# Heads and experts of a transformer block as one stage: how the softmax sums are inverted and spread, and what runs between

## The edit

The two functions become one, without a barrier between. The spreading matmuls, the 0/1 matrix and VectorE's and ScalarE's scaling and splitting of the head outputs are gone. Each chunk's sums are inverted on VectorE, written to memory and read back with every row repeated on 32 partitions into a part of `acc` (`SPREAD_IN`); GpSimd multiplies and splits. Chunks 0 and 1 are handled among heads 9 to 14. The layer norm's scaling moves from VectorE to ScalarE, the eps is ScalarE's bias, and the first expert's tiles are placed between turns and logits. The raw output weights of an expert (`oraw`) have one buffer where they had two, and the first expert's products write `y` instead of adding to a zeroed one.

```diff
 # SyncE
+                def spread(c):
+                    sp.wait_ge(inv_ready, c + 1)
+                    if c >= 1:
+                        sp.wait_ge(o_split, B * c)
+                    at = slice(c * HC * NT, (c + 1) * HC * NT)
+                    sp.dma_start(inv_rows[at], inv_all[at]).then_inc(inv_out, 16)
+                    sp.wait_ge(inv_out, 16 * (c + 1))
+                    for j in range(HC):
+                        h = c * HC + j
+                        row = inv_rows[h * NT:(h + 1) * NT].rearrange("(a t) r -> a (t r)", a=1)
+                        sp.dma_start(oT[j * DK:(j + 1) * DK, SPREAD_IN[c]], row.to_broadcast([DK, B * S])).then_inc(spread_in, 16)
+
                 for h in range(NH):
                     load(h)
+                    if h == 11:
+                        spread(0)
+                for c in range(1, DC - 1):
+                    spread(c)
+                sp.wait_ge(pv_ready, NS)
+                spread(DC - 1)
...
+                        sp.wait_ge(split[1 - j], r * 4 + 4 * j)
+                        apart(sp, T["waited"])
+                        sp.dma_start(oraw[:], io["op"][e]).then_inc(raw_in[j], 16)
 # GpSimd
+                def normalise(c, b):
+                    pool.wait_ge(o_copied, 4 * c + 3 + b)
+                    pool.wait_ge(spread_in, 16 * HC * (c + 1))
+                    link(pool.tensor_tensor(oT[:, c, side(b)], oT[:, c, side(b)], oT[:, SPREAD_IN[c], side(b)], ALU.mult))
+                    link(pool.tensor_copy(oThi[:, c, side(b)], oT[:, c, side(b)]))
+                    pool.tensor_tensor(oTlo[:, c, side(b)], oT[:, c, side(b)], oThi[:, c, side(b)].bitcast(F32),
+                                       ALU.subtract).then_inc(o_split, 1)
 
                 max_rows(0)
                 for k in range(1, NH + 3):
                     if k < NH:
                         max_rows(k)
                     if k >= 3:
-                        sums((k - 3) // B, (k - 3) % B)
-                for half in sums_in:
-                    pool.wait_ge(half, 16 * NH * B // 2)
+                        sums(k - 3)
+                    if k in (9, 10, 13, 14):
+                        normalise((k - 9) // 4, (k - 9) % 4)
+                    if k >= NH + 1:
+                        normalise(2, k - NH - 1)
+                normalise(3, 0)
+                normalise(3, 1)
 # TensorE, in the heads
                     units(0)
                     rows(0)
+                    units(1)
+                    rows(1)
                     if k + 1 < NH:
                         turn_max(k + 1)
-                    units(1)
-                    rows(1)
                     values(0, 1)
                     rows(2)
                     units(2)
                     rows(3)
+                    values(2, 3)
+                    rows(4)
                     units(3)
-                    rows(4)
-                    values(2, 3)
                     rows(5)
 # TensorE, after them (EARLY = 6)
+                for t in range(EARLY):
+                    if OUT[t] == COLSQ:
+                        pe.wait_ge(colsq_copied, 2)
+                    output(t, range(DC - 1))
+                for t in range(EARLY):
+                    output(t, (DC - 1,))
+                pe.wait_ge(sim_split, 2)
+                output(6, range(DC))
+                pe.wait_ge(o_copied, NS)
+                pe.wait_ge(l_copied, NS)
+                turn(0)
+                output(7, range(DC))
+                turn(1)
+                pe.wait_ge(x2_ready, 3)
+                logits(0)
+                pe.wait_ge(x2_ready, 4)
+                expert(1, 0)
+                turn(2)
...
+                pe.wait_ge(x2_ready, 8)
+                expert(1, 4)
+                logits(7).then_inc(logits_ready, 1)
+                pe.wait_ge(lo_ready, NT)
+                expert(1, 5)
+                expert(1, 6)
+                pe.wait_ge(logits_read, 1)
+                for n in range(7, U):
+                    expert(1, n)
 # ScalarE
+                def normed3(t):
+                    act.wait_ge(scale3_ready, t + 1)
+                    act.activation(xn3[:, t], x[:, t], ACT.Identity, bias=shift3[:, t:t + 1], scale=rstd[:, t:t + 1]).then_inc(xn3_ready, 1)
 # VectorE
+                def invert(c):
+                    at = slice(c * HC * NT, (c + 1) * HC * NT)
+                    for half in sums_in:
+                        dve.wait_ge(half, 32 * B * (c + 1))
+                    dve.reciprocal(inv_all[at], sums_all[at]).then_inc(inv_ready, 1)
...
                     for t in range(2, NT):
                         row_max(h, t)
+                        if t == 2 and h in (9, 13):
+                            invert((h - 9) // 4)
                 max_low(NH - 1)
+                invert(2)
+                invert(3)
```

More of the change, by code:

```diff
@@ L790, in latents_heads @@
     LOADS = 3 * 16
+    NS = NH // 2 * B
+    Q3 = 3 * H
+    U = 2 * NT
+    SPREAD_IN = (3, 0, 1, 2)
+    OUT = (0, 1, 2, 3, 4, 5, 0, 1)
+    YBANK = (3, 4, 5, 0, 1, 6, 7, 2)
+    EARLY = 6
     GROUPS = [(which, c, half) for c in range(DC) for half in range(2) for which in range(2)]
@@ L801, in latents_heads @@
         ps, x, ident, acc = T["ps"], T["x"], T["ident"], T["acc"]
[L802 to L816, removed]
         seen, lsum, linv, scale = (m.sb(n, [P, NT]) for n in ("seen", "lsum", "linv", "scale"))
@@ L819, in latents_heads @@
         varp, std, rstd = (m.sb(n, [P, NT]) for n in ("varp2", "std2", "rstd2"))
[L820 to L826, removed]
-        pT.append(T["latent"][:].rearrange("p a d -> p (a d)").rearrange("p (b n) -> p b n", b=B))
@@ L828, in latents_heads @@
-        mrow = [[m.sb(f"max_row_{h}{j}", [NT, P], F32R) for h in ("hi", "lo")] for j in range(2)]
+        primed, eps, shift3 = m.sb("primed", [P, 2]), m.sb("eps", [P, 1]), m.sb("shift3", [P, NT])
+        sim, simsq, simh = m.sb("sim", [P, DC, E]), m.sb("simsq", [P, DC, E]), m.sb("sim_halves", [P, DC, 2, E], F32R)
+        gates, egate, colsq = m.sb("gates", [P, E]), m.sb("egate", [P, E]), m.sb("colsq", [P, E])
+        rev_i, rev = m.sb("rev_i", [P, E], I32), m.sb("rev", [P, E])
+        with ExitStack() as until_groups:
+            g = Mem(nc, until_groups)
+            whi2, whiv = g.sb("W_qk_hi", [P, 2, D], F32R), g.sb("W_v_hi", [P, D], F32R)
@@ new lines, in attention_and_experts @@
+        with ExitStack() as in_heads:
+            hb = Mem(nc, in_heads).sb("head_sum_rows", [P, 2, S])
+        whi = [m.sb("expert_hi", [P, DC, Q3], F32R)[:], T["Wohi"][:, :, 0:Q3]]
+        lhi_w, llo_w = [whi2[:, 0], whi2[:, 1], whiv[:]], [T["latent_lo"][:, 2 + n] for n in range(3)]
+        with ExitStack() as in_heads:
+            g = Mem(nc, in_heads)
+            tri, closed_r, ident_r = g.sb("tri", [P, S]), g.sb("closed", [P, P], F32R), g.sb("ident_twice", [P, 2, P], F32R)
+            rmax, sums_all, inv_all = g.sb("head_max", [P, 2, NT]), g.sb("head_sums", [P, P]), g.sb("head_sums_inv", [P, P])
@@ new lines, in attention_and_experts @@
+        wlo = [m.sb("expert_lo", [P, DC, Q3], F32R)[:], T["Wolo"][:, :, 0:Q3]]
+        with ExitStack() as at_last:
+            attention_memory(Mem(nc, at_last), T)
+        qkT = m.sb("head_qkT", [P, 4, DC, B * S], F32R)
+        oThi, oTlo = qkT[:, 0], qkT[:, 1]
+        xnhi, xnlo = qkT[:, 2], qkT[:, 3]
+        with ExitStack() as in_heads:
+            g = Mem(nc, in_heads)
+            v = g.sb("v", [P, NT, D])
+            with ExitStack() as first:
+                f = Mem(nc, first)
+                aThi, aTlo = f.sb("accT_hi", [P, 2, DC, P], F32R), f.sb("accT_lo", [P, 2, DC, P], F32R)
+            qk3 = [g.sb(f"qk3_{j}", [3 * DK + 2, 2, B * S], F32R) for j in range(HC)]
+            with ExitStack() as first:
+                f = Mem(nc, first)
+                lhi, llo = f.sb("lat_hi", [P, 2, B * S], F32R), f.sb("lat_lo", [P, 2, B * S], F32R)
+                xn = f.sb("xn2", [P, XRING, D])
+            pT = [g.sb(f"head_probsT{i}", [P, B, 1280])[:] for i in range(RING - 1)]
+            mrow = [[g.sb(f"max_row_{h}{j}", [NT, P], F32R) for h in ("hi", "lo")] for j in range(2)]
@@ L830, in latents_heads @@
+        xn3, y, w = acc, T["y"], T["w"]
+        L, L2, key, sel1, sel2, on, g_on, ex = (acc[:, :, Q3 + i * E:Q3 + (i + 1) * E] for i in range(8))
+        words = T["gate_words"]
+        sig, norm_e, inv_e = (words[:, i * E:(i + 1) * E] for i in range(3))
+        rowsq, norm_n, inv_n, top, kmax, idle, gmax, gsum, ginv = (words[:, 4 * E + i * NT:4 * E + (i + 1) * NT] for i in range(9))
         dve_step, pool_step = m.sem("c_dve_step"), m.sem("c_pool_step")
@@ L845, in latents_heads @@
         unit_ready, p_ready = m.sem("unit_ready"), m.sem("hp_ready")
-        pv_ready, o_copied, l_copied = m.sem("hpv_ready"), m.sem("ho_copied"), m.sem("hl_copied")
+        pv_ready, o_copied, l_copied, o_split = m.sem("hpv_ready"), m.sem("ho_copied"), m.sem("hl_copied"), m.sem("o_split")
```

(226 more changed lines are left out.)

386 lines of the change are left out of this document (80 added, 306 removed).

## What the kernel has to compute

```python
x = x + xattn(layernorm(x), ctx, ctx, mask)          # 8192 keys, one head
x = x + attn(layernorm(x), W_dq, W_uq, W_dkv, W_uk, W_uv, W_o)
x = x + ffn(layernorm(x), sim_matrix, gates, q_proj, k_proj, v_proj, o_proj)

# attn: B=2, S=512, D=512, 16 heads of 32, causal
out = softmax(Q @ K.T / sqrt(32)) @ V                # per head
return out.reshape(B, S, 512) @ W_o

# ffn: E=16 experts, H=128, n = 1024 rows
logits = (x/|x|) @ (sim/|sim|) - sigmoid(gates)
w = softmax over the experts with logits > 0 (the best two if there is none)
q, k, v = (einsum('ne,neh->nh', w, einsum('nc,ech->neh', x, p)) for p in (q_proj, k_proj, v_proj))
o = softmax(q @ k.T / sqrt(H)) @ v
return einsum('enh,ehc->nc', einsum('ne,nh->enh', w, o), o_proj)
```

## The kernel as it stood

| what | value |
|---|---|
| median of 3 runs | 923.6 us |
| the profiled execution, and its span | 921.38 us, 919.5 us |
| TensorE / VectorE / ScalarE / GpSimd busy | 860.7 / 465.6 / 242.5 / 274.3 us |
| last product of the heads (L1033) ends | 460.3 us |
| first and last expert product (L1594) | 526.3 us, 790.2 us |
| projection products (L1539), from one start to the next | 0.23 us |
| VectorE's gate chain (L1468 to L1510) | 527.6 to 538.3 us |
| sums' transfers (`head_sums<-head_sum_rows`), issue to landing | 3.6 us, 32 of 2 KB |

### One profiled run, no edit

One profiled execution on the slowest core, in us unless ns is written; L12 is line 12 of the kernel. 1 busy time (PEld: TensorE's weight loads), 2 busy tenths in 40 slices (PEclk: granted clock), 3 DMA queues, 4 the chain that ended last, 5 costly groups with the idle time before them and its releaser, 6 DMA issues. The chain is left out here.

```text
span 919.5 us, 13450 instructions
## 1 busy us (share of the span) xinstructions
PE 860.7 (94%) x4723; PEld 722.5 (79%) x4723; DVE 465.6 (51%) x1021; ACT 242.5 (26%) x518; POOL 274.3 (30%) x240
## 2 busy tenths in 40 slices
PE   6888999999998997999949799999999999999997
PEld 5667888888877665666537799999999999777886
DVE  5945444444446656666338862222222222257777
ACT  4333232332332464565613300000000000043221
POOL 0019732223203201233231323352442432012333
PEclk9999999999999999999969799999999999999999
DMA  8222201111100155556031102113112110000001
GB/s 342 81 103 104 90 26 46 57 46 57 46 0 1 46 106 102 106 116 126 7 94 46 46 1 87 50 46 91 46 52 85 46 46 0 0 1 1 24 24 46
DMA packets 48712, 56.09 MB, mean 61 GB/s; under 512 B 4760, under 2 KB 33312, under 8 KB 48160
## 3 DMA queue, kind: packets, MB, share of 16 engines
q1 hardware_dynamic: 46624, 55.37, 20.5%
q0 software_dynamic: 2048, 0.20, 0.2%
HBM read 40.68 MB, written 2.10 MB: 47 GB/s over the span
## 5 line engine op out<-in xcount | busy, mean ns | idle before, releaser
L1517 DVE SCALAR_TENSOR_TENSOR acc<-ps,w,acc 128x384 f32<-128x384 f32 x128 | 78.7, 617 | 181.7 <-PE ps L1594 181.2
L1594 PE MATMUL ps<-expert_hi,xn3T_hi 128*128 128x384 f32 x256 | 87.9, 343 | 0.0
L1594 PE MATMUL ps<-expert_hi,xn3T_lo 128*128 128x384 f32 x256 | 87.6, 342 | 0.0
L1594 PE MATMUL ps<-expert_lo,xn3T_hi 128*128 128x384 f32 x256 | 87.6, 342 | 0.0
L1594 PE MATMUL ps<-Wv_hi,xn3T_hi 128*128 128x384 f32 x256 | 85.6, 334 | 0.0
L1594 PE MATMUL ps<-Wv_hi,xn3T_lo 128*128 128x384 f32 x256 | 85.6, 334 | 0.0
L1594 PE MATMUL ps<-Wv_lo,xn3T_hi 128*128 128x384 f32 x256 | 85.6, 334 | 0.0
L1231 DVE CUSTOM_DVE_ANT_0 ps<-ps,tri 128x128 f32<-128x128 f32 (+3 forms) x128 | 62.0, 506 | 33.9 <-PE ps L992 31.2
L1808 DVE SCALAR_TENSOR_TENSOR x<-ps,w,x 128x512 f32<-128x512 f32 x96 | 68.3, 749 | 19.5 <-PE ps L1713 19.5
L1723 ACT COPY qkT<-ps 128x512 f32<-128x512 f32 x4 | 2.2, 595 | 262.2 <-PE ps L1664 262.2
L539 ACT ACTIVATE probs<-probs,shift 128x512 f32<-128x512 f32 x32 | 23.2, 724 | 141.4 <-DVE shift L728 141.4
(11 more groups left out here) (322 smaller groups left out, 2089.6 us busy)
## 6 DMA issues: line engine op xcount, KB each, us to landing
qk<-head_qkT SPq DMA_DIRECT2D x48, 256.0 KB, 3.9
ctx_raw<-in_ctx_dram SPq DMA_DIRECT2D x10, 1024.0 KB, 5.0
expert_raw<-in_qp_dram SPq DMA_DIRECT2D x16, 256.0 KB, 2.8
expert_raw<-in_kp_dram SPq DMA_DIRECT2D x16, 256.0 KB, 3.3
expert_raw<-in_vp_dram SPq DMA_DIRECT2D x16, 256.0 KB, 3.8
expert_out_raw<-in_op_dram SPq DMA_DIRECT2D x16, 256.0 KB, 4.3
x<-in_x_dram SPq DMA_DIRECT2D x2, 1024.0 KB, 11.4
mask_rows_a<-in_mask_dram SPq DMA_DIRECT2D x2, 1024.0 KB, 14.1
```

The source lines that it names most:

```text
L1517: dve.scalar_tensor_tensor(out=y[:, t], in0=ps[:, (t + 4) % 8, 0:Q3], scalar=w[:, t, bass.ds(r * 2 + (j - 2), 1)], in1=y[:, t], op0=ALU.mu ...
L1594: ins = pe.matmul(ps[:, (t + 4) % 8, 0:Q3], a[:, d, tile(t)], b[j][:, d], start=i == 0, stop=i == 3 * DC - 1)
```

## Timing with the edit

The edit saved 1.0% of the run time.

The changed kernel takes 914.46 us (median of 4 runs, 913.21 to 916.69) against 923.7 us (four runs): ratio 0.990, 95% interval 0.989 to 0.992. It is 9 us, or 1.0%, faster; 23 us, or 2.5%, were forecast. The profiled spans are 911.3 and 919.5 us.

A forecast was written before the change was run, and what follows sets the result against it. TensorE was taken to set the end. After 460.3 us, logits end near 508, a 5 us stall and 120 tiles of 247 us end near 767 against 790.2: 23 us off, tail unchanged, giving 900.5 us (892 to 910).

The forecast's parts named there:

- GpSimd's extra 3 us pieces: In the heads: GpSimd's added normalising work delays its maximum transfers by about what the turn waits may shrink; net nothing.
- the waits for the maximum's turn: In the heads: TensorE's waits of 4.6 us, which may shrink; set at nothing against GpSimd's delayed transfers.
- The slowing case: Four normalising pieces among heads, plus memory trip, delay maximum transfers 6 us each; gate stall at half clock: 927 us; chance 0.04.
- the gate stall: Behind the logits: TensorE waits 5 us for the gate chain; in the slower case it runs on at half clock.
- The projection and logits: Behind the heads: 96 projection products 0.23 us apart end near 487 us, turns and logits near 508.
- the last trip through memory: Behind the heads: chunk 3's sums land near 467 us, their trip ends near 473, normalised by 477 and 480.
- Three more: Behind the logits: three further expert tiles cover 6 us of an 11 us gate chain, leaving a 5 us stall.
- The five tiles between the turns: Between turns and logits: the first five expert tiles, about 2.06 us each, are done by near 508 us.
- The end of the experts at 790.2 us: Last expert product in the kernel before; the changed kernel's end near 767 us was set against it, 23 us off.
- the tail: The stretch after the experts, taken to keep its 130 us.
- the same sum: From 460.3 us: logits near 508, stall 5 us, 120 tiles 247 us, end near 767 against 790.2: 23 us off.

## Afterwards

### Why the prediction was wrong

The forecast was 900.5 us (892 to 910); the kernel took 914.46. The direction was right and the size was not. **The main cause: normalising on GpSimd made the heads 11.8 us longer.** GpSimd normalises the first two chunks in four pieces of 3.3 us among the heads, in the same queue as the small transfers that bring each head's maxima to TensorE. With the four pieces moved to where GpSimd is idle, and nothing else changed, the heads end 10.3 us earlier and the kernel takes 906.6 us.

- *"GpSimd's extra 3 us pieces delay its maximum transfers by about as much; I set both at nothing."* This is the step that failed. The gain set against it, the waits for the maximum's turn, was real (4.6 us to nothing) but hardly shortened the heads (33.9 us for five of them before, 33.5 after). The cost was not nothing. GpSimd takes its instructions in order, so a maximum's transfer stood behind a wait for memory (2.3 us) and 3.3 us of arithmetic, over 4 us late. TensorE waited 4.5 and 2.9 us, and 10.8 us at granted clocks of 0.58 and 0.50 cost, by estimate, 5.0 more. The slowing case had this mechanism, at 24 us and a chance of 4%; half of that came true. It named a slow clock only for the gate stall, not behind these waits.
- *The arithmetic or the memory?* The arithmetic alone was not enough. With three of the pieces still ahead of a transfer but a head later, the rows from memory long there, the kernel took 904.07 us. Whether the wait for memory alone would have been enough was not run.
- *The projection and logits*, forecast to end 27 and 48 us behind the last head product, ended 28.7 and 50.8 us behind it. These steps held within about 3 us: each piece took 3.3 us (3 forecast), and the last trip through memory left GpSimd 5.5 us idle.
- *"Three more cover 6 us of an 11 us gate chain: a stall of 5 us."* The stall was 9.3. The gate chain, VectorE's operations from the logits to the experts' weights, took 14.8 us, because GpSimd's split of the third expert's weights ran inside it, and one VectorE operation went from 0.23 to 3.47 us. With that split held back the chain takes 10.3 us, the stall is 4.9 us and the kernel takes 909.99 us.
- *The five tiles between the turns* were counted as a gain. With them behind the logits the kernel takes 912.91 us, not told apart from 914.46: placed early they no longer cover the gate chain, and placed late they end that stall, but the turns and logits then run at a granted clock of 0.50 for 20 us.
- *The end of the experts at 790.2 us* was a misreading. The last product ends at 797.9, a tile takes 2.10 us, not 2.06, and the tail is 122 us, not 130. With these the same sum gives 26 us off in place of 23; behind the heads 20.0 were measured.

With both faults mended (pieces moved, split held back) the kernel takes 900.44 us, 22.8 us below the kernel before on the same chip. So the 23 us could be had; two collisions with GpSimd's work took 13 of them by the traces (911.3 against 898.2 us). That this time is the forecast's 900.5 is in part luck, as the same sum rightly read gives 26 us.

### What to carry to other kernels

Before work is moved to an engine because its busy share is low (30% here), read that engine's queue in order: a small transfer on which TensorE waits may stand behind it, and the place in the order decides, not the sum. A piece of 3.3 us cost nothing in a gap of 3.5 us. Further on in the order, ahead of a transfer and behind a wait for memory, it cost TensorE up to 4.5 us. A wait placed in such a queue (a trip through memory) takes its place like work, and here 7.4 us of TensorE's waits cost, by estimate, 5 us more in clock.
When an earlier stage is filled or shortened, look at what the release triggers elsewhere: here the first expert's products, done earlier, released a GpSimd split into VectorE's gate chain. And the length of a wait is not its price: twice the wait for the gates fell (from 9.3 to 2.7 us, and to nothing) and the time from the last head product to the end moved by 0.4 and 1.3 us, as the clock was at 0.50 for longer.

### What the runs showed of the hardware

- A GpSimd transfer of a 4 KB row took 1.6 us from issue to landing where no head's loads were under way, and 2.7 to 4.7 us beside them. In the kernel before this spread was there too (1.6 to 4.5 us), nearly all of it hidden by slack: TensorE waited for these rows 2.2 us in all.
- The granted clock fell not only behind waits. With the normalising pieces a head later it was 0.67 from 505 to 515 us, though TensorE was busy 9.4 us of the ten, as in the ten before at 1.00. With the first five expert tiles behind the logits it was 0.50 from 505 to 525 us, though TensorE was busy 9.6 and 10.0 us of ten. What decides it stays open here.
- An expert tile of 12 matmuls came every 2.10 us before and every 2.08 us after at the same granted clock of 1.00, which is some 2.5 us over 120 tiles. The operands lie elsewhere in SBUF; whether that is why was not tried.
